# First-half aggregation products split over four quarters of the TensorE array, and two bias additions placed earlier, in a graph-attention layer on eight cores

### What does this kernel compute?

```python
dep_emb = dep_emb_table[adj]
hi_t = einsum('bid,de->bie', h, W1_w[:HID])[:, :, None, :] + einsum('bijd,de->bije', dep_emb, W1_w[HID:]) + W1_b
hj_t = einsum('bjd,de->bje', h, W2_w[:HID])[:, None, :, :] + einsum('bijd,de->bije', dep_emb, W2_w[HID:]) + W2_b
relevance = sum(hi_t * hj_t, axis=-1)
A = softmax(where(adj != 0, relevance, NEG), axis=2)          # 64 x 64 for each graph
h_syn = relu(einsum('bij,bjd->bid', A, h) @ gcn_w + gcn_b)    # computed as relu(A @ (h @ gcn_w) + gcn_b)
out = layernorm(x + h_syn @ Wo_w + Wo_b)                      # float32, 384 features
```

### What was edited?

The sums of the first half (12 products of 128 rows, 128 columns and 128 moving columns) become 48 products of 64x64x64: for each chunk of features and each tile, block b of the attention matrix (partitions 64b to 64b+63, the rows of the array) with half f of the chunk (the columns of the array), in the order (b, f) = (0,0), (1,1), (0,1), (1,0). The products of the two row halves go to different PSUM banks, so a chunk takes two half banks in place of one bank: the first chunk lies in the bank of `att_ps` and the bank behind it, the second in the other two banks of `col_ps`, the third in two banks of `row_ps`. So TensorE gets two more waits: the relevances of the second half wait for the first ReLU, and y of its third tile for the third ReLU. ReLU of the first half reads the two banks and puts the columns in order. The second half is computed as before. On GpSimd the bias additions of tiles 0 and 1 of the first half no longer wait for the attention matrix of the first half, those of the other six tiles still do.

```diff
--- before.py
+++ after.py
@@ -159,12 +159,15 @@
                 res[:].rearrange("p t d -> p (t d)"),
                 w1T_sb[:].rearrange("p k d -> p (k d)")))
 
-        att_ps = ps("att_ps", [P, TILES, P])
-        col_ps = ps("col_ps", [P, KC, TOK])
+        front_ps = ps("front_ps", [P, 1 + KC, TOK])
+        att_ps = front_ps[:, 0, :].rearrange("p (t n) -> p t n", n=P)
+        col_ps = front_ps[:, 1:1 + KC, :]
         row_ps = ps("row_ps", [P, TILES, 512])
         m_ps = col_ps[:, :, 0:YW]
         z_ps = (col_ps, row_ps[:, 1:TILES, :])
-        c1_row_ps = att_ps[:].rearrange("p t n -> p (t n)")[:, 0:HID]
+        c1_row_ps = front_ps[:, 0, 0:HID]
+
+        first_h_ps = (front_ps[:, 0:2, 0:TOK // 2], front_ps[:, 2:4, 0:TOK // 2], row_ps[:, 2:4, 0:TOK // 2])
 
         c12_sum_ps = row_ps[:, 0, YW:YW + KC]
 
@@ -377,8 +380,13 @@
             def bias_tile(g, t):
                 nc.gpsimd.tensor_tensor(xb[g][:, t, :], xb[g][:, t, :], wo_b_sb[:], ALU.add).then_inc(xb_ready, 1)
 
+            pool.wait_ge(xn_in[0], 16)
+            bias_tile(0, 0)
+            bias_tile(0, 1)
             pool.wait_ge(attn_ready, 2)
-            for g in range(GROUPS):
+            bias_tile(0, 2)
+            bias_tile(0, 3)
+            for g in range(1, GROUPS):
                 pool.wait_ge(xn_in[g], 16)
                 for t in range(TILES):
                     bias_tile(g, t)
@@ -455,7 +463,7 @@
                 act.wait_ge(attnT_done, g)
 
                 act.wait_ge(h_done, KC * g)
-                nc.scalar.activation(attnT[:], att_ps[:].rearrange("p t n -> p (t n)"),
+                nc.scalar.activation(attnT[:], front_ps[:, 0, :],
                                      ACT.Identity).then_inc(attnT_ready, 1)
 
             def relu_part(g):
@@ -464,8 +472,13 @@
                     if g >= 1:
 
                         act.wait_ge(h_lo_ready, KC * (g - 1) + c + 1)
-                    nc.scalar.activation(h_sb[:, c, :], col_ps[:, c, :], ACT.Relu,
-                                         bias=gcn_b_sb[:, c:c + 1]).then_inc(relu_done, 1)
+                    if g == 0:
+                        nc.scalar.activation(h_sb[:, c, :].rearrange("p (t b n) -> p b t n", b=2, n=NODES),
+                                             first_h_ps[c].rearrange("p b (t n) -> p b t n", n=NODES), ACT.Relu,
+                                             bias=gcn_b_sb[:, c:c + 1]).then_inc(relu_done, 1)
+                    else:
+                        nc.scalar.activation(h_sb[:, c, :], col_ps[:, c, :], ACT.Relu,
+                                             bias=gcn_b_sb[:, c:c + 1]).then_inc(relu_done, 1)
 
                 act.wait_ge(relu_done, KC * (g + 1))
                 nc.scalar.activation(h_hi[g][:, KC - 1, :], h_sb[:, KC - 1, :], ACT.Identity).then_inc(h_last_hi_ready, 1)
@@ -1044,15 +1057,28 @@
                                           start=True, stop=True)
                 return mm
 
-            def h_part(g):
-                if g == 0:
-                    pe.wait_ge(first_attnT_ready, 2 * (NODES // SQUARE) ** 2)
-                else:
-                    pe.wait_ge(attnT_ready, g)
+            def first_h_part():
+
+                pe.wait_ge(first_attnT_ready, 2 * (NODES // SQUARE) ** 2)
+                pe.wait_ge(y_ready, TILES)
+                for c in range(KC):
+                    if c == KC - 1:
+                        pe.wait_ge(z_ready, 2 * KC)
+                    for t in range(TILES):
+                        for b, f in ((0, 0), (1, 1), (0, 1), (1, 0)):
+                            r = slice(b * NODES, (b + 1) * NODES)
+                            o = slice(c * P + f * NODES, c * P + (f + 1) * NODES)
+                            mm = nc.tensor.matmul(
+                                first_h_ps[c][f * NODES:(f + 1) * NODES, b, t * NODES:(t + 1) * NODES],
+                                y_sb[0][r, t, o], attnT[r, t * P + b * NODES:t * P + (b + 1) * NODES],
+                                start=True, stop=True)
+                    mm.then_inc(h_done, 1)
+
+            def last_h_part(g):
+                pe.wait_ge(attnT_ready, g)
                 pe.wait_ge(y_ready, TILES * (g + 1))
                 for c in range(KC):
-                    if g >= 1:
-                        pe.wait_ge(relu_done, KC * (g - 1) + c + 1)
+                    pe.wait_ge(relu_done, KC * (g - 1) + c + 1)
                     h_chunk(g, c).then_inc(h_done, 1)
 
             def out_tile(g, t):
@@ -1117,8 +1143,10 @@
             pe.wait_ge(c1c2_ready, 1)
             y_tile(1, 0)
             y_tile(1, 1)
-            h_part(0)
+            first_h_part()
+            pe.wait_ge(relu_done, 1)
             rel_part(1)
+            pe.wait_ge(relu_done, KC)
             y_tile(1, 2)
             y_tile(1, 3)
             untyped_ahead = pe.mark_branch_hint_location()
@@ -1131,7 +1159,7 @@
             pe.wait_ge(consts_ready, 3)
             transpose_part(1)
             out_tile(0, TILES - 1)
-            h_part(1)
+            last_h_part(1)
             out_by_chunk(1, (0, 1))
             out_by_chunk(1, (2,))
             for h in range(2):
```

### What did one profiled run look like?

How to read it: one execution, slowest core, us unless ns; L and a number is a source line. 1 busy time by engine, 2 the same in 40 slices (tenths; PEclk the granted TensorE clock), 3 DMA queues, 4 the chain that set the end, 5 groups by cost and what they waited for, 6 DMA issues and landing times.

```text
span 65.7 us, 1196 instructions; the slowest of 8 cores (64.6 to 65.7 us)
## 1 busy us (share of the span) xinstructions
PE 59.6 (91%) x412; PEld 55.4 (84%) x412; DVE 42.5 (65%) x126; ACT 33.0 (50%) x70; POOL 27.7 (42%) x37
## 2 busy tenths in 40 slices
PE   3999979999999999999999999999999999999200
PEld 3999937999998778898889999999999999999100
DVE  1014339889998910048189319995979999699960
ACT  0551215349039981740844368333496288978300
POOL 5408016579109999000019999900000679103000
PEclk9999999999999999999999999999999999999996
DMA  0697899999999976000000000000000020090634
GB/s 0 139 264 181 227 291 285 339 365 345 304 333 320 275 180 264 34 0 5 0 10 0 5 0 0 0 0 0 0 0 10 0 103 17 19 335 6 231 112 156
DMA packets 4534, 8.46 MB, mean 129 GB/s; under 512 B 621, under 2 KB 3502, under 8 KB 4526
## 3 DMA queue, kind: packets, MB, share of 16 engines
q1 hardware_dynamic: 4016, 7.83, 38.3%
q10 hardware_dynamic: 510, 0.53, 2.9%
HBM read 6.79 MB, written 1.57 MB: 127 GB/s over the span
## 4 chain that ended last, share of the span: by engine, by line
PE 72%; DMA 11%; DVE 10%; SPq 1%; issue 1%; DVEq 0%
DMA w2T_sb<-in_w21T_dram 11%; PE row_ps L925 10%; PE row_ps L927 10%; PE row_ps L926 10%; PE col_ps L1043 8%; PE att_ps L1030 5%; PE row_ps L946 4%; PE col_ps L927 3%; PE row_ps L950 3%; PE row_ps L955 3%; PE col_ps L926 3%; PE col_ps L925 3%; DVE stats L780 2%; DVE res L775 2%; DVE normed L812 1%; PE row_ps L1078 1%
## 5 line engine op out<-in xcount | busy, mean ns | idle before, releaser
L378 POOL TENSOR_TENSOR xb<-xb,wo_b_sb 128x384 f32<-128x384 f32 x8 | 8.4, 1092 | 8.0 <-DVE attn L652 8.0
L421 ACT ACTIVATE y_sb<-row_ps 128x386 f32<-128x386 f32 x8 | 3.6, 491 | 5.1 <-PE row_ps L927 5.1
L387 POOL TENSOR_TENSOR rstd<-var_eps,minus_half 128x1 f32<-128x1 f32 x4 | 2.3, 572 | 8.9 <-DVE var_eps L749 8.9
L1043 PE MATMUL col_ps<-attnT,y_sb 128*128 128x128 f32 x48 | 5.7, 275 | 0.0
L1043 PEld LDWEIGHTS col_ps<-attnT,y_sb 128*128 128x128 f32 x48 | 5.6, 192 | 0.0
L932 PE MATMUL col_ps<-ones 128*128 128x128 f32 x20 | 4.6, 429 | 1.0 <-DVE ones L555 1.0
L562 DVE CAST w2T_hi<-w2T_sb 128x386 fp32r<-128x386 f32 (+1 forms) x3 | 1.7, 570 | 5.8 <-DMA w2T_sb<-in_w21T_dram 5.7
L932 PEld LDWEIGHTS col_ps<-ones 128*128 128x128 f32 x20 | 4.3, 331 | 1.0 <-DVE ones L555 1.0
L370 POOL TENSOR_TENSOR xT_lo<-xT_sb,xT_hi 128x512 fp32r<-128x512 f32 x3 | 3.8, 1307 | 3.1 <-ACT xT_hi L435 3.1
L361 POOL TENSOR_TENSOR w2T_lo<-w2T_sb,w2T_hi 128x384 fp32r<-128x384 f32 (+1 forms) x2 | 2.6, 1314 | 5.8 <-DVE w2T_hi L562 5.8
L706 DVE TENSOR_TENSOR h_lo<-h_sb,h_hi 128x512 fp32r<-128x512 f32 x6 | 4.8, 808 | 0.3
(11 more groups left out here) (146 smaller groups left out, 166.9 us busy)
## 6 DMA issues: line engine op xcount, KB each, us to landing
xb<-in_xn_dram SPq DMA_DIRECT2D x2, 768.0 KB, 14.5
out_dram<-normed SPq DMA_DIRECT2D x7, 192.0 KB, 1.9
xT_sb<-in_xT_dram SPq DMA_DIRECT2D x3, 256.0 KB, 8.5
xT_sb<-in_xT_dram SPq DMA_DIRECT2D x1, 768.0 KB, 11.0
w1T_sb<-in_w21T_dram SPq DMA_DIRECT2D x3, 192.0 KB, 5.2
gcn_sb<-in_gcn_w_dram SPq DMA_DIRECT2D x3, 192.0 KB, 8.3
normed<-in_w2n_dram SPq DMA_DIRECT2D x1, 576.0 KB, 9.2
wo_sb<-in_wo_w_dram SPq DMA_DIRECT2D x1, 576.0 KB, 12.5
```

Source lines behind the costliest of these rows:

```text
L378: nc.gpsimd.tensor_tensor(xb[g][:, t, :], xb[g][:, t, :], wo_b_sb[:], ALU.add).then_inc(xb_ready, 1)
L421: nc.scalar.activation(y_sb[g][:, t, :], row_ps[:, t, 0:YW], ACT.Identity).then_inc(y_ready, 1)
L1043: mm = nc.tensor.matmul(col_ps[:, c, o], y_sb[g][:, t, c * P:(c + 1) * P], attnT[:, o], start=True, stop=True)
```

### How fast was the old version?

| | us |
|---|---|
| median of 3 runs | 67.4 (67.03 to 67.76) |
| the profiled execution | 67.47 |
| its span, slowest core | 65.7 (cores 64.6 to 65.7) |
| PE busy | 59.6 (91%) |
| DVE (VectorE) busy | 42.5 (65%) |
| ACT (ScalarE) busy | 33.0 (50%) |
| POOL (GpSimd) busy | 27.7 (42%) |
| mean granted TensorE clock, eight cores | 0.984 to 0.995 of full |

### What was expected?

The prediction took TensorE to bound the kernel, from the sums through the relevances to the next y tile. It summed 67.4 - 0.9 (sums) + 0.2 (layout change) = 66.7 us, range 66.0 to 67.9.

### What happened to the run time?

Faster: a run takes 1.2% less time than it did.

| | before | after |
|---|---|---|
| median of 19 runs, us | 67.45 (67.03 to 67.84) | 66.62 (66.06 to 67.14 but for one) |
| the profiled execution, us | 67.47 | 66.70 |
| its span, slowest core, us | 65.7 | 64.9 |

The ratio is 0.988 (95% interval 0.985 to 0.991): 0.83 us faster, between 0.6 and 1.0. One run of the changed kernel, 72.19 us, had the cores of one die at a lower granted clock, and the ratio leaves it out.

The account below looks back on a forecast made before the run.

Parts of the forecast that it names:

- The size of the gain in the sums: First half's sums on TensorE: 13 + 5 = 19 ns a record, 96 records about 1.8 us, 0.9 less than before.
- The change of the array's layout: On TensorE: one more change of the array's layout may cost 0.1 to 0.2 us.
- The two new waits: TensorE waiting for ReLUs: cost nothing; first ReLU ends near 38.85, sums about 39.2; third ReLU near 40.3, relevances 40.7.
- The splits on VectorE and the moved bias additions: Ahead of the product with Wo: 0.7 us slack, ReLU about 0.4 earlier, GpSimd disturbing splits less, so no new wait.
- The rest shifts with TensorE: Everything else in the kernel moves along with TensorE's gain; no separate size given.
- The rival for slower: Sums: 32 ns a record for issuing or weight load, unshared; 3.1 us, kernel 67.9 us; slower by over 1% had 0.12.

### Why was the prediction right, and where its steps missed?

The forecast was 66.7 us with even odds on over 1% faster; 66.62 us was measured, a ratio of 0.988 (0.985 to 0.991). The total is right, its terms less so: the gain in the sums was 0.3 us larger than forecast, and 0.3 us were lost at the end of the kernel, for which the forecast had nothing. That the two cancel is luck.

**The main cause.** The 0.83 us comes from the first half's sums. From their start to the start of the relevances TensorE took 2.77 us before and 1.56 after, 1.21 less, on the chain of waits in every core. It is the four quarters side by side that do it. With two row halves of 64x128 in their place, which leave out the zero blocks just as well, this stretch took 2.82 us and the kernel 67.59 us, ratio 1.000. With the same 64x64x64 products in an order that stays in one quarter for four tiles it took 3.77 us. Column halves alone were not run, so it isn't shown that the row halves are needed: the relevances, products of all 128 rows with 64 weight and 64 moving columns, also start in pairs every 58 ns.

**The size of the gain in the sums (mis-sized).** I had put 19 ns on a record (each float32 product leaves two), 13 ns of shared work and 5 ns fixed, so 1.8 us and 0.9 saved. Measured were 16 ns, 1.56 us, 1.21 saved. The 5 ns were paid by every record in my sum, but four records start within 20 ns of each other and the next four 58 ns after the first: what is fixed is paid once for four. And it isn't the moving columns that I divided by four which set the pace: with 32 instead of 64 of them the sums took the same (1.53 us in place of 1.56). It is the load of the weights: 112 ns for 128 columns, with 128 or with 64 moving columns, and 58 ns for 64 columns. The Trainium skill, "TensorE: Matmul & The Clock Gate", section "LDWEIGHTS (loading the stationary operand)", has a load's time go by its columns and not by its rows; from its formula, columns over 1.2, comes an estimate of 107 ns for 128 columns and 53 for 64. The trace agrees (112 ns for a pair of loads of 64 rows and 128 columns, 112 for one of 128 rows, 58 for four loads of 64 columns). The Trainium skill, "TensorEngine Tiling (Array Packing)", section "Overview", gives up to 2x for a contraction of 64 or less; the row halves alone brought none of that here, 2.82 us against 2.77.

**The change of the array's layout.** I took 0.1 to 0.2 us, and 0.2 in the sum, with no row behind it; the stretch ahead of the sums grew by 0.09 us (24.04 to 24.13), in the kernel with two row halves too. Somewhat too large. The Trainium skill, "TensorEngine Tiling (Array Packing)", section "Tiling Modes", lets a change of the tiling mode drain the array, which fits this.

**The two new waits,** of the relevances for the first ReLU and of the next y tile for the third. Forecast to cost nothing, and they do: relevances and y follow without a gap. But the first was closer than I had it: the first ReLU ended 0.11 us ahead of the relevances, not 0.35, as the sums were shorter than I thought.

**The splits on VectorE and the moved bias additions.** I expected no new wait of the product with Wo for the split of the sums, with slack helped by GpSimd working earlier. Right: the slack is 1.4 us. The run with the additions put back shows how much hung on it: the product with Wo then waits for the last low part, the work on TensorE and behind it is 0.36 us longer, and the kernel takes 67.02 us, ratio 0.992 (0.988 to 0.996).

**"The rest shifts with TensorE" (missed).** Up to the last normalisation it does, to 0.01 us. Behind it 0.30 us are lost. The 144 additional instructions move the places at which TensorE's queue fetches its next 16 KB, and one fetch now falls at 56.6 us, among the stores of the output, where the one before came at 49.9 us. The store issued 0.5 us ahead of it lands after 3.2 to 3.7 us instead of 1.9 to 2.0 in every core: its last packets start one by one when the fetch ends, about one DMA engine's share. So the fetch holds them up; that they wait for it on the same DMA engine is argued. The kernel before, with 144 more instructions and its old sums, gets the same tail (2.62 us, against 2.29), and the changed kernel with 112 more, 256 over the kernel before and so a whole piece, loses it (2.25 against 2.58). How the delay reaches the last store stays open; the last fetch of all ends later too, 0.50 us ahead of the end of the last normalisation instead of 1.14. Nor is the 0.3 us confirmed by the times of those two kernels, 71.33 and 69.41 us, as both started at the lower clock for longer (1.2 GHz up to 9.1 to 15.2 us in the first, up to 14.1 in the second, up to 4.6 to 6.5 before). The Trainium skill, "Runtime: NRT & Kernel Launch", section "Instruction fetch mechanics", calls such a crossing mostly hidden; for TensorE that holds here (the stretch with the fetch takes 23.41 us, as before), for the stores beside it not.

The sum by measured terms: 1.21 - 0.09 - 0.30 = 0.82 us, against 0.83 measured (0.6 to 1.0). It leaves out the start of the kernel, where the one profiled execution was 0.21 us later than before (12.80 against 12.59 us) and single cores differ by 1 us.

**The rival for slower**, that a 64-column record costs 32 ns by issuing or loading whatever its quarter, would have given 3.1 us for the sums and 67.9 us. It had the right cause, the load of weights, and the wrong extent: loads of different quarters run at the same time.

### What carries over to other kernels?

Where every float32 product has new weights, and as many weight columns as moving columns or more, the load of the weights set the pace here: shrinking the contraction or the moving side bought nothing (2.82 us against 2.77), fewer weight columns in each product with neighbours in other quarters of the array did (1.56 us). Where one engine's work gets shorter, look at what it leans on: two bias additions had to leave VectorE's way here, or 0.36 of the 1.12 us won up to the last normalisation were lost. And count instructions as traffic: 144 more of them moved a 16 KB fetch among the last stores, and the stretch behind the last normalisation grew by 0.3 us, so compare the stretch behind the last instruction of work in both traces.
